# A Mamba-2 and mixture-of-experts layer: decayed B and C made by ScalarE from PSUM, skip term added outside of the matmuls

**Trace summary.** The page is one execution under the profiler, slowest core; times in us unless marked ns, Lnnn a source line. Parts: engine busy times, 40 slices in busy tenths (PEclk is TensorE's granted clock), DMA queues, the critical chain, the costliest instruction groups (busy, mean ns, idle before and its releaser), DMA issues.

```text
span 718.8 us, 11435 instructions
## 1 busy us (share of the span) xinstructions
PE 607.5 (85%) x3265; PEld 413.0 (57%) x3265; DVE 519.8 (72%) x1580; ACT 293.6 (41%) x706; POOL 267.4 (37%) x279
## 2 busy tenths in 40 slices
PE   3776889889988989999899799998978653999994
PEld 1335557545855666576557546764756532777762
DVE  1643847898699788878978897698868887455550
ACT  3344545344454434535444353455132000454551
POOL 4133342333432323334333233434241302457854
PEclk9997999899999999999999899999989865999998
DMA  9100200100310301031002101100620521699732
GB/s 298 33 0 2 67 0 2 38 0 1 96 38 0 97 0 37 0 95 33 4 15 81 36 0 57 38 8 0 204 86 1 165 82 44 180 257 290 180 60 25
DMA packets 37360, 47.67 MB, mean 66 GB/s; under 512 B 5460, under 2 KB 32448, under 8 KB 37184
## 3 DMA queue, kind: packets, MB, share of 16 engines
q1 hardware_dynamic: 32320, 40.17, 18.0%
q0 software_dynamic: 4992, 6.97, 4.9%
HBM read 34.63 MB, written 12.88 MB: 66 GB/s over the span
## 4 chain that ended last, share of the span: by engine, by line
PE 41%; DVE 39%; issue 12%; ACT 5%; DVEq 1%; DMA 0%; POOL 0%; POOLq 0%; ACTq 0%; SPq 0%
PE bR L615 9%; DVE acc L1390 6%; PE bSM L835 4%; PE bR L621 3%; DVE dtv L1369 2%; DVE first L1607 2%; DVE acc L1393 2%; DVE keys L1610 2%; PE bY L817 2%; PE bSEG L788 2%; PE bTR L788 2%; PE bY L571 2%; DVE sc L1500 2%; PE bR L649 2%; PE bSEG L525 2%
## 5 line engine op out<-in xcount | busy, mean ns | idle before, releaser
L615 PE MATMUL bR<-front 128*128 128x512 f32 x288 | 156.3, 681 | 26.9 <-DVE acc L1393 25.2
L615 PEld LDWEIGHTS bR<-front 128*128 128x128 f32 x288 | 57.2, 213 | 88.2 <-issue 50.9
L1199 POOL TENSOR_TENSOR xc<-cth,acc 128x512 f32<-128x512 f32 x40 | 51.0, 1274 | 145.6 <-ACT cth L922 144.9
L1390 DVE SCALAR_TENSOR_TENSOR acc<-bR,cw,acc 128x511 f32<-128x511 f32 x80 | 59.8, 747 | 22.6 <-ACT acc L915 19.6
L1206 POOL TENSOR_TENSOR sq<-sq 128x256 f32<-128x256 f32 x32 | 23.5, 735 | 116.0 <-ACT sq L989 116.0
L571 PE MATMUL bY<-xc,dskip_diag 128*128 128x128 f32 x256 | 54.2, 295 | 0.9 <-ACT csT L965 0.9
L621 PE MATMUL bR<-wout,g 128*128 128x256 f32 x224 | 51.4, 389 | 1.7 <-DVE ms L1459 1.7
L572 PE MATMUL bY<-Wt,xd 128*128 128x128 f32 x256 | 51.4, 284 | 0.0
L1190 POOL TENSOR_TENSOR Wt<-Ex,cbm 128x512 f32<-128x512 f32 x32 | 42.2, 1319 | 20.0 <-issue 18.4
L1285 POOL DMA_INDIRECT g<-rows,idxT x32 | 32.2, 1005 | 45.4 <-issue 41.5
L621 PEld LDWEIGHTS bR<-wout,g 128*128 128x128 f32 x224 | 43.0, 195 | 8.4 <-DVE ms L1459 2.3
(11 more groups left out here) (269 smaller groups left out, 1388.5 us busy)
## 6 DMA issues: line engine op xcount, KB each, us to landing
rows<-xr SPq DMA_DIRECT2D x8, 640.0 KB, 3.3
front<-in_x SPq DMA_DIRECT2D x8, 512.0 KB, 3.6
xres<-in_x SPq DMA_DIRECT2D x8, 512.0 KB, 5.9
out_y<-yo SPq DMA_DIRECT2D x8, 512.0 KB, 4.9
wgu<-in_w_gate SPq DMA_DIRECT2D x12, 192.0 KB, 4.0
wgu<-in_w_up SPq DMA_DIRECT2D x12, 192.0 KB, 4.4
wdr<-in_w_down SPq DMA_DIRECT2D x12, 192.0 KB, 5.1
front<-in_w_gate SPq DMA_DIRECT2D x10, 192.0 KB, 4.4
```

Of the source, the lines that this page charges most:

```text
L615: last = mm(dst[:], win[:, k, m * P:(m + 1) * P], xnT[:, k, :], start=(k == 0), stop=(k == KD - 1))
L1199: tt(xc[:, par, c], cth[:, n % 2], acc[:, n % 2], ALU.mult).then_inc(xc_ready, 1)
L1390: stt(a[:, k:L], src[:, 0:L - k], cw[:, c, 3 - k:4 - k], a[:, k:L], ALU.mult, ALU.add).then_inc(conv_step, 1)
```

**Timings so far.**

- median of 3 runs: 723.44 us (723.25 to 726.3)
- the profiled execution: 720.54 us, its span 718.8 us
- busy, share of the span: PE: 607.5 us, 85%
- DVE: 519.8 us, 72%
- ACT: 293.6 us, 41%
- POOL: 267.4 us, 37%
- chain that ended last, by engine: PE 41%, DVE 39%, issue 12%, ACT 5%
- mean granted TensorE clock: 0.929

**Computes.**

```python
xc = silu(causal_conv(proj_xBC))                 # x_ssm (4 heads x 128), B (64), C (64)
dt = softplus(dt_raw + dt_bias);  dA = dt * -exp(A_log)
# in chunks; A_cs = cumsum(dA) within one chunk
Y_diag = einsum(C, B, exp(segsum(dA)), x * dt)
states = einsum(B, exp(A_cs[-1] - A_cs), x * dt)  # "decayed B"
Y_off  = einsum(C, previous_state, exp(A_cs))     # "decayed C"
y = Y_diag + Y_off + x_ssm * D[:, None]           # skip term
y = y * rsqrt(mean(y * y) + eps)
out = (y * silu(z)) @ W_out.T
```

**Patch.** The skip term D*x no longer goes through PE as a product with a diagonal matrix, accumulated in bY. ACT scales x by D into the place of g, DVE adds bY to it (`add_skip`), ACT squares the sum, and DVE multiplies it by the gate in place, later in its list. Decayed B and C (`bd`, `cs`) move from DVE, which took them from a copy of bSM in SBUF, to ACT, which reads bSM and scales by head; the copy is gone. Cumulative sums of dA and their exponentials are made once a sequence and not once a tile. The factors 0.25 of C·B and of decayed C move into the 0.5 by which the silu of B and C is now scaled.

```diff
@@ PE: front
-                    pe.wait_ge(cb_ready, at(s, TILES, j - 1))
+                    pe.wait_ge(bd_ready, at(s, TILES - 1, j - 1))
...
-                dcol = dA[:, par, j * H:(j + 1) * H]
-                last = mm(bSM[:, 2 * P:2 * P + H], tri[:], dcol, start=True, stop=True)
-                for hl in range(2):
-                    last = mm(bSM[hl * N:(hl + 1) * N, 2 * P + H:2 * P + H + 2], ones[:, 0:N],
-                              dcol.rearrange("p (a b) -> p a b", b=2)[:, :, hl], start=True, stop=True)
+                if j == 0:
+                    cum, tot, end = 2 * P, 2 * P + TILES * H, 2 * P + CUM
+                    mm(bSM[:, cum:tot], tri[:], dA[:, par], start=True, stop=True)
+                    for hl in range(2):
+                        last = mm(bSM[hl * N:(hl + 1) * N, tot:end], ones[:, 0:N],
+                                  dA[:, par].rearrange("p (n b) -> p n b", b=2)[:, :, hl], start=True, stop=True)
@@ PE: back
-                    pe.wait_ge(g_ready, at(s, TILES, j - 1))
+                    pe.wait_ge(sum_ready, at(s, TILES, j - 1))
...
-                    mm(bY[:, h * P:(h + 1) * P], dskip_diag[:, h], xc[:, par, h, tile], start=True, stop=False)
-                    last = mm(bY[:, h * P:(h + 1) * P], xd[:, b, h], Wt[:, b, h], start=False, stop=(j == 0))
+                    last = mm(bY[:, h * P:(h + 1) * P], xd[:, b, h], Wt[:, b, h], start=True, stop=(j == 0))
@@ ACT
-                fn(ec[:, b], sm[:, b, P:P + 6], ACT.Exp).then_inc(ec_ready, 1)
+            def cumulative_exp(s, par):
+                act.wait_ge(cb_ready, at(s, TILES, 0))
+                if some(s) or s >= 2:
+                    act.wait_ge(s_ready, at(s - 2, 3, 2))
+                fn(ec[:, par], bSM[:, 2 * P:2 * P + CUM], ACT.Exp).then_inc(ec_ready, 1)
+
+            def decays(s, par, j):
+                b = j % 2
+                act.wait_ge(cb_ready, at(s, TILES, j))
...
+                if j > 0:
...
+                    for h in range(H):
+                        last = fn(cs[:, b, h], bSM[:, P + N:2 * P], ACT.Copy,
+                                  scale=ec[:, par, j * H + h:j * H + h + 1])
+                    last.then_inc(cs_ready, 1)
+                if j < TILES - 1:
...
+                    for h in range(H):
+                        last = fn(bd[:, b, h], bSM[:, P:P + N], ACT.Copy, scale=Ex[:, b, h, P - 1:P])
+                    last.then_inc(bd_ready, 1)
+
+            def skip(s, par, h):
+                act.wait_ge(xc_ready, at(s, 5, h + 1))
...
+                fn(g[:, par, h], xc[:, par, h], ACT.Copy, scale=dsk[:, h:h + 1]).then_inc(skip_ready, 1)
@@ ACT: square
-                act.wait_ge(y_ready, at(s, TILES, j))
+                act.wait_ge(sum_ready, at(s, TILES, j))
...
-                fn(sq[:, j % 2].rearrange("p h q -> p (h q)"), bY[:], ACT.Square).then_inc(sq_ready, 1)
+                fn(sq[:, j % 2], g[:, par, :, j * P:(j + 1) * P], ACT.Square).then_inc(sq_ready, 1)
@@ ACT: order in a turn (excerpt)
                     scale_x(it, par, 2)
                     seg_exp(it, 2)
+                    square(it, par, 1)
+                    decays(it, par, 2)
@@ DVE: read_small, decays
-                stt(cbm[:, b], bSM[:, 0:P], 0.25, tri[:], ALU.mult, ALU.mult)
-                cp(sm[:, b], bSM[:, P:2 * P + 6]).then_inc(cb_ready, 1)
-            def decays(s, j):
...
-                    tt(bd[:, b], sm[:, b, 0:N].rearrange("p (o n) -> p o n", o=1).to_broadcast([P, H, N]),
-                       Ex[:, b, :, P - 1:P].to_broadcast([P, H, N]), ALU.mult).then_inc(bd_ready, 1)
-                if j > 0:
-                    stt(cs[:, b], sm[:, b, N:2 * N].rearrange("p (o n) -> p o n", o=1).to_broadcast([P, H, N]),
-                        0.25, ec[:, b, 0:H].rearrange("p (h o) -> p h o", o=1).to_broadcast([P, H, N]),
-                        ALU.mult, ALU.mult).then_inc(cs_ready, 1)
+                tt(cbm[:, b], bSM[:, 0:P], tri[:], ALU.mult).then_inc(cb_ready, 1)
@@ DVE: add_skip, tile_out
+            def add_skip(s, par, j):
+                dve.wait_ge(y_ready, at(s, TILES, j))
...
+                y = g[:, par, :, j * P:(j + 1) * P]
+                tt(y, bY[:].rearrange("p (h q) -> p h q", h=H), y, ALU.add).then_inc(sum_ready, 1)
...
-                tt(g[:, par, :, j * P:(j + 1) * P], bY[:].rearrange("p (h q) -> p h q", h=H),
-                   sz[:, par, :, j * P:(j + 1) * P], ALU.mult).then_inc(g_ready, 1)
+                tt(y, y, sz[:, par, :, j * P:(j + 1) * P], ALU.mult).then_inc(g_ready, 1)
@@ DVE: order in a turn (excerpt)
                 if hasB:
-                    state(it, 1)
-                    tile_out(it, par, 1)
+                    state(it, par, 1)
+                    add_skip(it, par, 1)
                 if hasA:
                     conv(a, 1)
                 if hasB:
                     read_small(it, 2)
-                    decays(it, 2)
...
                 if hasC:
                     route_groups(c, ch)
+                if hasB:
+                    tile_out(it, par, 1)
```

More of the change, by code:

```diff
@@ L50 @@
 ROUNDS = CAP // 8
+CUM = TILES * (H + H // 2)
 def overlaps(c):
@@ L122, in build @@
         dsk = sb("dsk", [P, H])
-        dskip_diag = sb("dskip_diag", [P, H, P])
+        ahead = sb("ahead", [P, PER_LOT * P])
         bias_b = sb("bias_b", [P, E])
@@ L159, in build @@
         cbm = sb("cbm", [P, 2, P])
-        sm = sb("sm", [P, 2, P + 6])
-        ec = sb("ec", [P, 2, 6])
+        ec = sb("ec", [P, 2, CUM])
         Wt = sb("Wt", [P, 2, H, P])
@@ L250, in build @@
         eqs = S[:].rearrange("p n a q -> p (n a q)")
-        ahead = dskip_diag[:].rearrange("p h q -> p (h q)")[:, 0:PER_LOT * P]
         place = sq[:].rearrange("p n h q -> p (n h) q")
@@ L319, in build @@
         ds_ready, s_ready = S_("ds_ready"), S_("s_ready")
-        y_ready, skip_made = S_("y_ready"), S_("skip_made")
+        y_ready, skip_ready, sum_ready = S_("y_ready"), S_("skip_ready"), S_("sum_ready")
         g_ready, sq_ready, sqh_step, ss_ready = S_("g_ready"), S_("sq_ready"), S_("sqh_step"), S_("ss_ready")
@@ L514, in front @@
                         pe.wait_ge(ex_ready, at(s - 1, TILES, TILES - 1))
-                        pe.wait_ge(cb_ready, at(s - 1, TILES, TILES - 1))
+                        pe.wait_ge(cs_ready, at(s - 1, TILES - 1, TILES - 2))
                 else:
@@ L528, in front @@
                 mm(bSM[:, 0:P], xc[0:N, par, 4, tile], ct0[:, par, tile], start=True, stop=True)
-                tr(bSM[:, P:2 * P], xc[:, par, 4, tile], ident[:])
-                dcol = dA[:, par, j * H:(j + 1) * H]
-                last = mm(bSM[:, 2 * P:2 * P + H], tri[:], dcol, start=True, stop=True)
-                for hl in range(2):
-                    last = mm(bSM[hl * N:(hl + 1) * N, 2 * P + H:2 * P + H + 2], ones[:, 0:N],
-                              dcol.rearrange("p (a b) -> p a b", b=2)[:, :, hl], start=True, stop=True)
+                last = tr(bSM[:, P:2 * P], xc[:, par, 4, tile], ident[:])
+                if j == 0:
[4 more added lines that the diff above has]
+                                  dA[:, par].rearrange("p (n b) -> p n b", b=2)[:, :, hl], start=True, stop=True)
                 last.then_inc(small_ready, 1)
@@ L561, in back @@
                 if j > 0:
-                    pe.wait_ge(g_ready, at(s, TILES, j - 1))
+                    pe.wait_ge(sum_ready, at(s, TILES, j - 1))
                 elif not isinstance(s, int) or s > 0:
-                    pe.wait_ge(g_ready, at(s - 1, TILES, TILES - 1))
-                tile = slice(j * P, (j + 1) * P)
+                    pe.wait_ge(sum_ready, at(s - 1, TILES, TILES - 1))
                 pe.wait_ge(w_ready, at(s, TILES, j))
@@ L605, in project @@
                         pe.wait_ge(consts_ready, 2)
-                        pe.wait_ge(skip_made, 1)
                 if name == "dt":
@@ L921, in conv_tanh @@
                 act.wait_ge(cth_step, at(s, 5, n))
-                fn(cth[:, n % 2], cth[:, n % 2], ACT.Copy, bias=1.0).then_inc(cth_ready, 1)
+                unit = 0.5 if n == 0 else 1.0
+                fn(cth[:, n % 2], cth[:, n % 2], ACT.Copy, bias=unit, scale=unit).then_inc(cth_ready, 1)
             def z_tanh(s, n):
@@ L945, in seg_exp @@
                 fn(Ex[:, b].rearrange("p h q -> p (h q)"), bSEG[:], ACT.Exp).then_inc(ex_ready, 1)
-                act.wait_ge(cb_ready, at(s, TILES, j))
-                if j >= 2:
-                    act.wait_ge(s_ready, at(s, 3, j - 2))
-                    if j == 3:
[L951 to L954, removed]
-                fn(ec[:, b], sm[:, b, P:P + 6], ACT.Exp).then_inc(ec_ready, 1)
+            def cumulative_exp(s, par):
[5 more added lines that the diff above has]
+                b = j % 2
+                act.wait_ge(cb_ready, at(s, TILES, j))
+                if j == 0:
+                    act.wait_ge(ec_ready, at(s, 1))
+                act.wait_ge(ex_ready, at(s, TILES, j))
+                last = None
+                if j > 0:
```

(98 more changed lines are left out.)

**Outcome.** The kernel now needs 2.3% more time.

The kernel after takes 741.68 us (median of 4 runs, 738.73 to 750.53), the kernel before on the same chips 724.0 us. The ratio is 1.0226, 95% interval 1.019 to 1.0262: slower by 2.3%, where 703 us had been forecast. The ratio leaves out the run of 750.53 us, which fell in a slower state of the chip, so it is smaller than the 1.0244 of the two medians. The profiled execution took 741.07 us, its span is 739.3 us.

The account below looks back on a forecast made before the run. PE and DVE, both nearly full, were taken as the bound. Sparing 3.6 to 4.1 us a sequence over nearly eight sequences gives 28 to 32 us; two thirds, about 20 us, leads from 723.4 to 703 us, range 690 to 721.

Parts of the forecast that it names:

- PE and DVE, both nearly full, as the limit: Steady loop: PE busy 63.1 and DVE 59.2 of 69.6 us, so only relieving both engines can shorten the turn much.
- 3.5 us a sequence that PE is spared by the skip products: On PE's chain, 16 skip products of 0.22 us a sequence go, 3.5 of about 4.1 us spared there.
- at least 3.6 us a turn that DVE is spared net: On DVE, 6.4 us of decayed B and C go, four additions of 2.8 us come, a copy goes too.
- The 6.4 us a turn that went: On DVE, three decayed C products of 1.36 us and three decayed B products of 0.77 us go.
- give back a third of the gain: On ACT, 24 scaled copies, estimated 6 us, and four skip products, partly ahead of taps, cost a third of the gain.
- The way named for ending slower: ACT's four new blocks each delay a tap or bSM's release 1.5 us, 6 us a sequence, ending at 739; slower: 0.10.

**Why the prediction was wrong.**

The forecast was 703 us (690 to 721, 83% for faster), the measurement 741.7 us beside 724.0 us before.

- The forecast took PE and DVE, both nearly full, as the limit, so that sparing both shortens the turn. The first half held, the conclusion did not. PE lost 25 us of busy time over the span and DVE 28 us, and six turns of the loop took 418.9 in place of 399.1 us. In this kernel the end is set by a path that goes from engine to engine through waits; busy shares of 85 to 91% don't say that either list is the path.
- It counted 3.5 us a sequence that PE is spared by the skip products. The size was right, the use was not: with 16 products a sequence put back on PE (28 us of work) the changed kernel took 749.8 us, only 8 us more.
- It counted at least 3.6 us a turn that DVE is spared net. It was 3.9 us (51.4 to 47.5 in the short turn). But the sum set gone work against added work as if it did not matter where they stand, and took the difference as time of the turn. This is the step that failed. The added work, a separate gate product of 0.75 us a tile on average, came ahead of convolutions and of the step that ends the shared expert, and PE's next projection waits for those: with the product cut to one column the change took 726.5 us, 15 us less. The 6.4 us a turn that went (decayed B and C) were at places where DVE then had to wait for ACT: its taps and the router's exponential, 28.1 and 19.6 us of idle time over the loop, where the kernel before had 6.4 and none. And most of the 6.4 us was not work: with the same lines of DVE and only the skip term changed, these six operations took 0.42 us each, 2.5 us a turn. The rest was time in which a product of POOL's ran beside them (see the last section), and part of it came back elsewhere: the router's first step went from 0.28 to 1.19 us.
- It let ACT's copies, standing ahead of taps, give back a third of the gain. The mechanism was right and its size far off. With nothing changed but squares and decays moved behind the tap, the tanh of conv 1, the router's exponential and the gate's tanh, the kernel took 719.3 us, 22 us less, where the third given back was about 10 us.
- The way named for ending slower (each of four blocks on ACT delays a tap or the release of bSM by 1.5 us, 739 us) comes near the measured 741.7 us, in part by luck. The taps were late as it says. But PE's waits in the loop hold none for the release of bSM, and it had no term for DVE's extra product, which measured 15 us; the four delays of 1.5 us were an assumption that no run measured one by one.

The main cause of the measured outcome is that PE waits for DVE's convolutions: over the loop the projections of the Mamba block 35.6 us in place of 17.8, and those of the shared expert 12.7 in place of next to none. Two things make them late. DVE has an extra pass over g in front of them: cut to one column, the kernel takes 726.5 us, 15 us less. And ACT's list has squares and decays in front of what DVE waits for: moved behind it, the kernel takes 719.3 us, 22 us less. Beside them, the loss itself is 17.7 us (724.0 to 741.7). By parts, the skip term's change alone made the kernel 2.9% slower (743.9 us) and decayed B and C alone 0.8% faster (717.3 us). The two mendings were not made together, so whether they add is open; nor was the better order tried on the kernel before, whose DVE, though, waited only 6.4 us for taps in the loop. Which of the moved squares and decays matters most was not run either; the trace has the router's exponential and the tap of the first convolution as the longest waits of DVE, 3.3 us each in the short turn.

TensorE's clock does not explain the loss by itself. It was at 1.2 GHz a little more often after (mean granted clock 0.908 beside 0.929), but with the decays moved it was 0.905 in a kernel of 719.3 us. Whether a part of each time is due to it is open: runs of the kernel before go from 720.1 us at 0.932 to 726.5 us at 0.918.

**What to carry to other kernels.**

When work moves from a busy engine to an idle one, ask for each moved operation what stands behind it in the new list and who waits for that; an engine at 41% is free on average, not at that moment. Behind the operations that another engine waits for was the right place here, worth 22 us with no work changed. And a fused pass that is split in two (read PSUM and gate, into read PSUM and add, then gate) can cost nearly its full price on an engine whose results the others wait for: 16.9 us of DVE became 15 us of the kernel. Last, look at the shortest and the longest run of an operation before its mean is counted as work that can be spared: the mean of 1.36 us of decayed C held 0.42 us of work.

**What the runs showed of the hardware.**

The router's first step on DVE, which adds 1 to 128 x 256 values in SBUF, took 0.28 us before and 1.19 us after, in the same code. In the timeline of the kernel before it runs while POOL is idle:

```profile
346.17 0.28 DVE L1499 TENSOR_SCALAR lex<-lex 128x256 f32<-128x256 f32 x1
```

In the kernel after it starts 0.2 us behind a product of POOL's, and ends 0.15 us after it has ended:

```profile
351.71 1.27 POOL L1235 TENSOR_TENSOR xc<-cth,acc 128x512 f32<-128x512 f32 x1 [0.65 <-ACT cth L921]
351.94 1.19 DVE L1528 TENSOR_SCALAR lex<-lex 128x256 f32<-128x256 f32 x1 [3.27 <-ACT lex L1026]
```

The Trainium skill, page "SBUF — State Buffer", section "Who interferes with whom", has a pair of ports that DVE and GpSimd (POOL) share. A DVE instruction in a mode that reads by two ports, which a `tensor_scalar` can enter, and a GpSimd one block each other: the first to start holds the pair for its whole instruction. A DVE instruction with two SBUF inputs contends with a GpSimd one that reads SBUF. By that rule this step waits out POOL's product, and the trace agrees: it ends at 353.13 us, POOL's product at 352.98.

The same is seen in the gate product, which has both inputs in SBUF: its mean is 753 ns in the whole change and 887 ns with the skip term's change alone, where the addition that reads bY from PSUM has 690 ns in both. It is seen most in decayed C of the kernel before, which reads two SBUF inputs:

```profile
344.65 1.31 POOL L1199 TENSOR_TENSOR xc<-cth,acc 128x512 f32<-128x512 f32 x1
344.76 1.48 DVE L1423 SCALAR_TENSOR_TENSOR cs<-sm,ec 128x256 f32<-128x256 f32 x1
```

In the kernel before, 23 of its 24 runs start at most 0.25 us after a product of POOL's has started and end 0.27 to 0.29 us after that has ended; the one with no work of POOL's beside it took 0.41 us. With only the skip term changed, all 24 took 0.42 us. So the time of an operation with SBUF operands depends on what POOL does beside it, and a pass moved from PSUM to SBUF operands can become longer by it.

TensorE at the lower clock, from PE's timeline in the kernel after. It had waited 2.35 us for a convolution, the granted clock from 338 to 341 us is 0.52 (1.2 GHz for nearly all of it), and four matmuls took 3.54 us where the same four take 1.98 us in the kernel before after a wait of 1.26 us:

```profile
337.74 3.54 PE L613 MATMUL bR<-front 128*128 128x512 f32 x4 [2.35 <-DVE acc L1429]
```

So a wait of PE can be paid a second time, with 1.56 us here.
